# Group-norm application moved to GpSimd and ACT, a new chunk order, and VectorE's batch work behind both row maxima

## The edit

The scaling of x moves from VectorE to GpSimd (one block in each pair of steps 16 to 19), its cast from VectorE to ACT (pairs 18 to 21), the low part's subtraction to pairs 20 to 23. The q/k chunks of the last head pair take slots 14 to 17 and the output projection's chunks 0, 1 and 2 to 7 take slots 12, 13 and 18 to 23, with the residual loads moved to match. In VectorE's order both row maxima of a pair of steps come ahead of the reciprocals and of the norm's work, and these come ahead of the second step's low parts. The norm's work spreads: statistics one a pair in pairs 2 to 9, channel means in pair 10, group sums and variance in pair 12, Newton steps in pairs 13 to 15. The first batch's norm, in the setup, stays on VectorE.

```diff
--- before.py
+++ after.py
@@ -52,8 +52,9 @@
     UNITS = STEPS // 4
     PRE = 8
     NCH = 32
-    STAT = 43
-    GROUP_IN, GROUP_OUT, X_HIGH = 15, 16, 37
+    STAT = 35
+    GROUP_IN, GROUP_OUT = 15, 16
+    NORM_AT = 12
     SCALE_Q = float(HD) ** -0.5
     assert T == 1024 and C == 512 and HD == 64 and SCALE_Q == 0.125
 
@@ -97,6 +98,7 @@
         sums = sb("sums", [P, 2, 4], F32)
         rcp = small[:, 56:60]
         nmax = small[:, 60:62]
+        a_x, b_x = xstat[:, 88:92], xstat[:, 92:96]
 
 
         scores = ctx.enter_context(nc.psum_tensor("scores", [P, 2, T], F32))
@@ -118,6 +120,8 @@
         s_x_in = sem("s_x_in")
         s_stat = sem("s_stat")
         s_gsum = sem("s_gsum")
+        s_xap = sem("s_xap")
+        s_xhi = sem("s_xhi")
         s_xlo = sem("s_xlo")
         s_scores = sem("s_scores")
         s_max = sem("s_max")
@@ -146,14 +150,15 @@
         QK, V, PROJ = "qk", "v", "proj"
         KINDS = [("k", 0), ("k", 1), ("q", 1), ("q", 0)]
 
+        SLOTS = ([(QK, 0, (1, j)) for j in range(4)] + [(V, 0, (1, j)) for j in range(4)] +
+                 [(QK, 0, (2, j)) for j in range(4)] + [(PROJ, -1, r) for r in (0, 1)] +
+                 [(QK, 0, (3, j)) for j in range(4)] + [(PROJ, -1, r) for r in range(2, 8)] +
+                 [(QK, 1, (0, j)) for j in range(4)] + [(V, 1, (0, j)) for j in range(4)])
+        LAST_QK = {0: 27, 1: 3, 2: 11, 3: 17}
+        assert len(SLOTS) == NCH and all(SLOTS[m][2] == (p, 3) for p, m in LAST_QK.items())
+
         def slot(b, m):
-
-            w, j = divmod(m, 8)
-            if j < 4:
-                return (QK, int(w == 3), ((w + 1) % PAIRS, j))
-            if w in (0, 3):
-                return (V, int(w == 3), (int(w == 0), j - 4))
-            return (PROJ, -1, (w - 1) * 4 + j - 4)
+            return SLOTS[m]
 
         def active(b, m):
             kind, db, _ = slot(b, m)
@@ -179,10 +184,10 @@
         def pair_split(b, p):
 
             if p:
-                return number(b, 8 * (p - 1) + 3) + 1
+                return number(b, LAST_QK[p]) + 1
             if isinstance(b, int) and b == 0:
                 return 4
-            return number(b - 1, 27) + 1
+            return number(b - 1, LAST_QK[0]) + 1
 
         def parity(b):
             return b % 2
@@ -319,7 +324,7 @@
             bns = xstat[:, 0:48].rearrange("p (n s) -> p n s", s=6)
             mv = xstat[:, 48:56].rearrange("p (c s) -> p c s", s=2)
             gin, gout = xstat[:, 56:64], xstat[:, 64:72]
-            t1, var, t3, y, a_x, b_x = [xstat[:, 72 + 4 * i:76 + 4 * i] for i in range(6)]
+            t1, var, t3, y = [xstat[:, 72 + 4 * i:76 + 4 * i] for i in range(4)]
 
             class Norm:
                 def __init__(self, b):
@@ -387,14 +392,6 @@
                     self.settle()
                     self.mark(dve.scalar_tensor_tensor(out=b_x, in0=gout[:, 0:4], scalar=-1.0, in1=a_x,
                                                        op0=ALU.mult, op1=ALU.mult))
-
-                def apply(self, c):
-                    self.settle()
-                    self.mark(dve.tensor_scalar(xs[:, c, :], xs[:, c, :], a_x[:, c:c + 1], b_x[:, c:c + 1],
-                                                ALU.mult, ALU.add))
-                    self.settle()
-                    self.mark(dve.tensor_copy(xn_hi[:, c, :], xs[:, c, :]))
-                    assert self.n == X_HIGH + 2 * c
 
             def normalise_first():
                 n0 = Norm(0)
@@ -406,8 +403,12 @@
                 for _ in range(3):
                     n0.newton()
                 n0.factors()
+                n0.settle()
                 for c in range(CB):
-                    n0.apply(c)
+                    dve.tensor_scalar(xs[:, c, :], xs[:, c, :], a_x[:, c:c + 1], b_x[:, c:c + 1],
+                                      ALU.mult, ALU.add).then_inc(s_xap, 1)
+                    dve.wait_ge(s_xap, c + 1)
+                    dve.tensor_copy(xn_hi[:, c, :], xs[:, c, :]).then_inc(s_xhi, 1)
                 assert n0.n == STAT
 
             dve.wait_ge(s_par_in, 64)
@@ -472,33 +473,34 @@
             def batch(b):
                 first, last = isinstance(b, int) and b == 0, isinstance(b, int) and b == B - 1
                 norm = None if last else Norm(b + 1)
-                for k in range(STEPS):
-                    K, u, i = STEPS * b + k, k // 4, k % 4
-                    if not (last and k >= STEPS - 2):
-                        row_max(K + 2, k % 2)
-                    if norm and k == 36:
+                for k in range(0, STEPS, 2):
+                    K, u, i, p = STEPS * b + k, k // 4, k % 4, k // 2
+                    more = not (last and k >= STEPS - 2)
+                    if more:
+                        row_max(K + 2, 0)
+                    if norm and p == NORM_AT:
                         norm.group_out()
                     for half in range(2):
-                        low(K, k % 2, i % 2, i // 2, half, u % 2)
+                        low(K, 0, 0, i // 2, half, u % 2)
+                    if more:
+                        row_max(K + 3, 1)
                     if i == 0 and not (first and u == 0):
                         reciprocals(UNITS * b + u - 1, (u - 1) % 2, not (first and u == 1))
-                    if i == 3 and not (first and u == 0):
+                    if norm:
+                        if 2 <= p < 10:
+                            norm.stats(p - 2)
+                        if p == 10:
+                            norm.channel_means()
+                        if p == NORM_AT:
+                            norm.variance()
+                        if NORM_AT < p <= NORM_AT + 3:
+                            norm.newton()
+                        if p == NORM_AT + 3:
+                            norm.factors()
+                    for half in range(2):
+                        low(K + 1, 1, 1, i // 2, half, u % 2)
+                    if i == 2 and not (first and u == 0):
                         normalise(UNITS * b + u - 1, not (first and u == 1))
-                    if norm:
-                        if 20 <= k < 28:
-                            norm.stats(k - 20)
-                        if k == 32:
-                            norm.channel_means()
-                        if k == 36:
-                            norm.variance()
-                        if 37 <= k < 40:
-                            norm.newton()
-                        if k == 39:
-                            norm.factors()
-                        if 40 <= k < 44:
-                            if k == 40:
-                                dve.wait_ge(s_chunk, number(b, 19) + 1)
-                            norm.apply(k - 40)
                 if norm:
                     assert norm.n == STAT
 
@@ -556,15 +558,17 @@
                     if not active(b, m):
                         continue
                     c = number(b, m)
-                    if kind == QK and what[1] == 3 and 0 < m // 8 < 3 and not first:
+                    if m == LAST_QK[2] and not first:
+                        load_residual(b - 1, 0)
+                        load_residual(b - 1, 1)
+                    if m == LAST_QK[0] and not first:
                         for r in range(2):
-                            if m // 8 > 1:
-                                sp.wait_ge(s_out[r], 16 * (4 * (b - 1) + 2))
-                            load_residual(b - 1, (m // 8 - 1) * 4 + r)
+                            sp.wait_ge(s_out[r], 16 * 4 * b)
+                            hold(sp)
                     if kind == PROJ:
                         sp.wait_ge(s_split, c + 1)
                         store(b - 1, what)
-                        if what % 4 < 2:
+                        if what < 6:
                             sp.wait_ge(s_out[what % 2], 16 * (4 * (b - 1) + what // 2 + 1))
                             load_residual(b - 1, what + 2)
 
@@ -605,7 +609,7 @@
 
             def x_low(b, c):
 
-                pool.wait_ge(s_stat, STAT * b + X_HIGH + 2 * c)
+                pool.wait_ge(s_xhi, CB * b + c + 1)
                 pool.tensor_tensor(xn_lo[:, c, :], xs[:, c, :], xn_hi[:, c, :], ALU.subtract).then_inc(s_xlo, 1)
 
             def split(b, kind, what, c, flat, high, n, vno, proj_r):
@@ -641,6 +645,13 @@
                 pool.tensor_copy(on_hi[:, at], onorm[:]).then_inc(s_onh, 1)
                 pool.wait_ge(s_onh, unit + 1)
                 pool.tensor_tensor(on_lo[:, at], onorm[:], on_hi[:, at], ALU.subtract).then_inc(s_on, 1)
+
+            def x_apply(b, c):
+                if c == 0:
+                    pool.wait_ge(s_stat, STAT * (b + 1))
+                    hold(pool)
+                pool.tensor_scalar(xs[:, c, :], xs[:, c, :], a_x[:, c:c + 1], b_x[:, c:c + 1],
+                                   ALU.mult, ALU.add).then_inc(s_xap, 1)
 
             for c in range(CB):
                 x_low(0, c)
@@ -671,8 +682,10 @@
                             out_split(UNITS * b + u - 2, parity(b), u - 2)
```

(14 more changed lines are left out.)

## The program it belongs to

```python
xn = group_norm(x, gamma, beta)                          # 32 groups, eps 1e-5
qkv = einsum('oc,bchw->bohw', qkv_w, xn) + qkv_b
q, k, v = split(qkv, 3, axis=1)                          # each to (b, 8, 64, 1024)
attn = softmax(einsum('bhdt,bhds->bhts', q, k) / 8, axis=-1)
h = einsum('bhts,bhds->bhdt', attn, v).reshape(b, c, h, w)
return x + einsum('oc,bchw->bohw', proj_w, h) + proj_b
```

## Baseline

| | |
|---|---|
| median of 3 runs | 4444.33 us |
| profiled execution, its own time | 4449.15 us |
| its span | 4447.4 us |
| TensorE matmul busy | 4169.4 us (94%) |
| VectorE busy | 3242.4 us (73%) |
| ACT busy | 2626.2 us (59%) |
| GpSimd busy | 1287.7 us (29%) |
| mean granted clock of TensorE | 0.987 |

### Profiler output for the unedited kernel

How to read it: one execution, slowest core, us unless ns; L and a number is a source line. 1 busy time by engine, 2 the same in 40 slices (tenths; PEclk the granted TensorE clock), 3 DMA queues, 4 the chain that set the end, 5 groups by cost and what they waited for, 6 DMA issues and landing times.

```text
span 4447.4 us, 95789 instructions
## 1 busy us (share of the span) xinstructions
PE 4169.4 (94%) x34920; PEld 2820.1 (63%) x34920; DVE 3242.4 (73%) x5705; ACT 2626.2 (59%) x4673; POOL 1287.7 (29%) x1483
## 2 busy tenths in 40 slices
PE   4989999999999999999999999999999999999997
PEld 3657566665666657666575666656666566665764
DVE  6777767777677777777767777676777767777774
ACT  4656566565665656556565665656656566565664
POOL 2222322323223232232322323232232322323221
PEclk9999999999999999999999999999999999999999
DMA  2000000100001010010100001000010100101001
GB/s 81 1 25 2 28 32 20 39 2 32 28 20 39 2 57 2 20 39 11 48 2 25 35 20 39 2 29 30 20 39 2 47 13 20 39 6 34 1 27 46
DMA packets 50480, 111.92 MB, mean 25 GB/s; under 512 B 6720, under 2 KB 6720, under 8 KB 49984
## 3 DMA queue, kind: packets, MB, share of 16 engines
q1 hardware_dynamic: 49984, 105.41, 6.7%
HBM read 71.84 MB, written 33.55 MB: 24 GB/s over the span
## 4 chain that ended last, share of the span: by engine, by line
PE 69%; DVE 17%; issue 9%; ACT 3%; DVEq 1%; ACTq 0%; DMA 0%; SPq 0%; POOLq 0%; POOL 0%
PE tr L854 18%; PE scores L840 16%; PE mix L824 14%; PE acc L863 12%; PE mix L812 7%; DVE small L439 5%; DVE pt_lo L445 5%; ACT pt_hi L705 2%; PE acc L871 2%; DVE rb L457 2%; DVE xstat L340 1%; ACT prob L699 1%; DVE xs L393 1%; DVE xstat L378 1%; DVE onorm L464 1%
## 5 line engine op out<-in xcount | busy, mean ns | idle before, releaser
L445 DVE SCALAR_TENSOR_TENSOR pt_lo<-tr,pt_hi 128x512 f16<-128x512 f32 x2048 | 1319.2, 686 | 1011.8 <-ACT pt_hi L705 1010.7
L699 ACT ACTIVATE prob<-scores,small 128x1024 f32<-128x1024 f32 x1024 | 1142.9, 1116 | 1061.5 <-DVE small L439 783.7
L705 ACT ACTIVATE pt_hi<-tr 128x512 f16<-128x512 f32 x2048 | 1108.6, 594 | 665.9 <-PE tr L854 665.8
L439 DVE TENSOR_REDUCE small<-scores 128x1 f32<-128x1024 f32 x1024 | 1248.1, 1219 | 104.8 <-PE scores L840 87.4
L854 PE MATMUL tr<-ident,prob 128*128 128x128 f32 x8192 | 1148.4, 283 | 79.9 <-DVE pt_lo L445 79.9
L854 PEld LDWEIGHTS tr<-ident,prob 128*128 128x128 f32 x8192 | 893.4, 143 | 387.4 <-DVE pt_lo L445 215.0
L863 PE MATMUL acc<-pt_hi,v_hi 128*64 128x256 f16 x4096 | 591.3, 285 | 1.2 <-DVE onorm L466 1.2
L840 PE MATMUL scores<-k_hi,q_hi 64*128 64x512 f32 x2048 | 463.3, 448 | 132.5 <-ACT prob L699 101.3
L863 PE MATMUL acc<-pt_lo,v_hi 128*64 128x256 f16 x4096 | 566.5, 273 | 0.0
L863 PE MATMUL acc<-pt_hi,v_lo 128*64 128x256 f16 x4096 | 566.3, 273 | 0.0
L863 PEld LDWEIGHTS acc<-pt_hi,v_hi 128*64 128x64 f16 x4096 | 228.6, 108 | 374.0 <-issue 371.1
(11 more groups left out here) (113 smaller groups left out, 4663.5 us busy)
## 6 DMA issues: line engine op xcount, KB each, us to landing
xs<-in_x SPq DMA_DIRECT2D x16, 2048.0 KB, 7.6
hs<-in_x SPq DMA_DIRECT2D x128, 256.0 KB, 2.6
out<-hs SPq DMA_DIRECT2D x128, 256.0 KB, 2.1
pt_hi<-in_L_conv_qkv_w SPq DMA_DIRECT2D x12, 256.0 KB, 2.7
pt_hi<-in_L_conv_proj_w SPq DMA_DIRECT2D x4, 256.0 KB, 2.7
pt_lo<-in_L_conv_gn_gamma SPq DMA_DIRECT2D x1, 256.0 KB, 3.8
pt_lo<-in_L_conv_gn_beta SPq DMA_DIRECT2D x1, 256.0 KB, 4.4
bias<-in_L_conv_qkv_b SPq DMA_DIRECT2D x1, 6.0 KB, 4.5
```

What stands on the lines that cost most here:

```text
L439: dve.tensor_reduce(nmax[:, buf:buf + 1], scores[:, buf, :], AX.X, ALU.max, negate=True).then_inc(s_max, 1)
L445: dve.scalar_tensor_tensor(out=pt_lo[at], in0=tr[:, half], scalar=P_SCALE, in1=pt_hi[at], op0=ALU.mult, op1=ALU.subtract).then_inc(s_plo, 1)
L699: act.activation(prob[:, buf, :], scores[:, buf, :], ACT.Exp, bias=nmax[:, buf:buf + 1], scale=1.0, accum_out=sums[:, ubuf, i:i + 1]).then ...
L705: act.activation(dst, tr[:, half], ACT.Copy, scale=P_SCALE).then_inc(s_phi, 1)
```

## Timing with the edit

The kernel now needs 4.4% less time.

The changed kernel takes 4247.64 us (median of 4 runs, 4245.64 to 4250.52) against 4445.74 us of the kernel before (median of 4, 4443.54 to 4447.74): ratio 0.9555, 95% interval 0.9538 to 0.9572, 198 us less. The profiled spans are 4243.9 and 4447.4 us, 203.5 us apart.

What follows compares the result with a forecast made beforehand. The prediction took TensorE to set the pace outside the norm and VectorE's order to bound the norm's stretch. 13.6 us a batch less 2.6 gave 11 in 15 batches: 4444 - 165 = 4279, set at 4285 us, range 4250 to 4340.

Steps and rivals of the forecast that it cites:

- The pace: Outside the norm TensorE sets the pace: two pairs of steps take 15.92 us, one 7.96, and that stays.
- The bound in the norm's stretch: In the norm's stretch VectorE's work ahead of a row maximum delays the exponential (3.43 us at k = 40), then scores and transposes.
- The loss: The norm costs about 13.6 us a batch: 10.6 us over six pairs of steps, plus 3 for statistics and means.
- The leftover: 2.6 us a batch stay lost to overruns and late splits, so the gain is 11 us in each of 15 batches.
- waits that might not be seen: Part of the stall may belong to unseen waits, so the likeliest case is 4285 us instead of 4279.
- the sum: Whole-kernel gain: 11 us in each of 15 batches, 165 us, taking 4444 to 4279 us.
- The long operations off VectorE: Two long operations leave VectorE in the norm; ACT's four casts and GpSimd's four scalings find idle time; no separate size.
- The way to the other side: If the gap before the second low parts isn't free, reciprocals cost 0.91 us in 256 units, 233 us: about 4512; chance slower 0.03.

## Afterwards

### Why the direction was right and the gain larger than predicted

The kernel took 4247.6 us where 4285 (4250 to 4340) had been predicted: 198 us gained against about 160. The main cause of the gain is VectorE's order. With the norm's work and the reciprocals moved behind both row maxima, and nothing else changed in the kernel before, it took 4318.3 us, 129.8 us less; and with scaling and cast on VectorE, the same work ahead of the second maximum cost 147.8 us more than behind it (4395.8 against 4248.0 us).

- **The pace.** It was said that two pairs of steps (a unit) take 15.92 us, set by TensorE, and that this stays. Right for full units: after the change every unit of a loop batch takes 15.91 to 16.02 us, except about the loop's turn.
- **The bound in the norm's stretch.** It was said that work ahead of a maximum holds the exponential and through it TensorE. Right: the exponential's waits for the maximum fell from 783.7 to 27.1 us.
- **The loss.** It was put at 13.6 us a batch. From step k = 20 to 48 of a batch the seven units took 124.5 us before, and seven at the pace make 111.4, so it was 13.1. Well sized.
- **The leftover, the step that failed.** It was said that 2.6 us a batch would be left over for overruns and late splits, which made the gain 11 us in each of 15 batches. Those units took 111.6 us after the change, 0.1 us over the pace, and not 2.6. A loop batch gained 12.5 us, 22 us more over batches 1 to 14 than forecast. The margin stood on no row, and the room was larger than its idle time: the reciprocals with scaling and cast, 2.4 us of work put on VectorE behind the maxima, cost nothing measurable (4248.0 us). The forecast went from 4279 to 4285 us for waits that might not be seen; in full units none remained.
- **The units with fewer chunks, left out of the sum.** In the first batch no output projection runs, and in the last four units of the last batch no q/k or v chunks of a next one. TensorE has less to do there, and in the last batch's chain of waits VectorE and ACT set the pace, before and after (start, length, what):

```profile
4380.82 1.28 DVE pt_lo L445 x2
4382.22 0.75 DVE rb L457 x4
4382.97 1.14 DVE small L439
```

```profile
4183.42 1.29 DVE pt_lo L446 x2
4184.71 1.16 DVE small L440
```

  The reciprocals were on the chain and are off it: such a unit fell from 14.90 to 14.03 us. The first batch gained 20.6 us where 11 had been counted, the last 5.6 where none had. In the first, TensorE's clock is a part: k = 40 to 44 ran at a mean of 0.72 of the full clock before (21.06 us) and at 1.00 after (14.58 us). The 9.6 us more in the first batch and the 5.6 in the last, with the 22 of the leftover and 1.3 of the setup, are what the 203.5 us between the two spans have over the 165 of the sum.
- **The long operations off VectorE.** The prediction named this as one half of what the change does. With both back on VectorE behind the maxima the time was 4248.0 us, so their share is nothing that these runs can measure. Ahead of the maximum they have a price: with all the other work ahead of it as well, the kernel took 4375.7 us with the two on GpSimd and ACT and 4395.8 us with them on VectorE, 20.0 us apart.
- **What the order alone leaves.** 70.7 us, mostly in the pairs that scale two blocks: these hold more work than the gap does, and the second scaling meets GpSimd's subtraction of the first and takes 2.73 us instead of 0.81. With one block a pair, on VectorE, and the subtraction two pairs later, every scaling is back at 0.81 us and the kernel at 4248.0 us. That kernel also has the new chunk order and the norm's other work spread, and no run changes one block a pair alone. The new chunk order makes the time for the later subtraction: with the old one 14.2 us came back, of which 0.64 us in each batch is a wait of slot 24, the first chunk that reads the new xn, for its low part.
- **The way to the other side.** It would have been slower, 4512 us, if the gap ahead of the second low parts were not free. It is: beside the reciprocals 1.42 us of it stay idle.

GpSimd's part was missing from the sum. With the reciprocals alone ahead of the second maximum the changed kernel took 4318.4 us. In loop batches that cost 3.6 us each, all in the units in which GpSimd scales or subtracts for the norm; the other units stayed as they were. Beside the subtraction the four small tensor_scalar operations take 2.48 us instead of 0.74. The Trainium skill, "SBUF — State Buffer", section "Who interferes with whom", states that VectorE's copies, casts and tensor_scalar can take the port pair shared with GpSimd, and that whoever comes second stands still for the other's whole instruction. The lengths agree: 0.81 us of the scaling and 2.14 us of the subtraction that it met make 2.95, a little over the 2.73 us measured. Which of the two came first the rows don't settle, as they start 0.04 us apart (1568.44 and 1568.48); it was the scaling that was held.

Open: the 19 us by which the kernel with everything ahead of the second maximum beat its forecast, how the first batch's extra gain splits between the order and the clock, and what the lower clock cost in k = 40 to 44 of the other batches.

### What to carry to other kernels

Where an engine runs its work in the order in which it was written, ask of each side job what stands behind it and who waits for that. First move it behind the operation that starts the next chain, into the gap that this chain leaves, and move it to another engine only if it doesn't fit there: here the place was worth 147.8 us, and the other engines nothing measurable in the right place and 20.0 us in the wrong one. Size a gap by what it held in a run, not by its idle time less a margin (2.28 us of idle time held 2.4 us of work), and check the stretches where the pacing engine has less to do, since there the same operation is on the chain. Side work beside a GpSimd pass took over three times its time here (0.81 to 2.73 us), so keep it off the chain even where its usual length would fit.

### What the runs showed of the hardware

VectorE's tensor_scalar operations stretched beside a GpSimd subtraction (0.74 to 2.48 us for four of 128x64, 0.81 to 2.73 us for one of 128x1024), while a row maximum from PSUM that began in the same moment as the subtraction didn't: 1.21 us at 1796.68 in the changed kernel, the subtraction at 1796.70. The same page and section of the Trainium skill states that a tensor_reduce never contends with GpSimd on this chip; this row agrees.

TensorE's granted clock fell behind a stretch in which it had to wait: to a mean of 0.92 in k = 40 to 44 of the kernel before, after a unit with TensorE busy for 17.5 of 20.9 us, while it stayed at 1.00 in the same units of the changed kernel.
